# Attention: the maxima's rows written to and read from HBM on ScalarE's queue instead of SyncE's

## What was changed

The write of the maxima's rows is issued by ScalarE directly behind its own copy of them, and the read by ScalarE six heads later, each with its waits; SyncE's part is taken out.

```diff
--- before.py
+++ after.py
@@ -1214,6 +1214,13 @@
                     eng.wait_ge(mrow_ps, s + 2)
                     after(eng, mwrote, (s + 1) * 16)
                     nc.scalar.activation(e.a_mrow[0:MR, :], e.bank_b16[T_BANK][0:MR, 0:P], ACT.Copy).then_inc(mrow_done, 1)
+                    eng.wait_ge(mrow_done, s + 2)
+                    after(eng, mstack, (s + 1) * 16)
+                    nc.scalar.dma_start(e.bounce_m, e.a_mrow[0:MR, :]).then_inc(mwrote, 16)
+                if h == at["mrow"] + 7 and live(s + 1):
+                    eng.wait_ge(mwrote, (s + 2) * 16)
+                    nc.scalar.dma_start(qs[STACK:STACK + M_ROWS, (par + 1) % 4, :, :].rearrange("c h t -> c (h t)"),
+                                        e.bounce_m.rearrange("(c g) q -> c (g q)", c=PIECES)).then_inc(mstack, 16)
                 if cross and h == at["operand"][0] + 1 and live(s + 4):
                     b = s + 4
                     eng.wait_ge(qk_ps, b + 1)
@@ -1390,14 +1397,6 @@
                         for c in range(PIECES):
                             k0 = (r * PIECES + c) * AD
                             eng.dma_start(ks[k0:k0 + AD, q4, :, :].rearrange("d h t -> d (h t)"), e.bounce[v1, 1, r].rearrange("(d h) t -> d (h t)", h=AH)).then_inc(stacked, 16)
-            if live(s + 1):
-                b = s + 1
-                eng.wait_ge(mrow_done, b + 1)
-                after(eng, mstack, b * 16)
-                eng.dma_start(e.bounce_m, e.a_mrow[0:MR, :]).then_inc(mwrote, 16)
-                eng.wait_ge(mwrote, (b + 1) * 16)
-                eng.dma_start(qs[STACK:STACK + M_ROWS, (par + 1) % 4, :, :].rearrange("c h t -> c (h t)"),
-                              e.bounce_m.rearrange("(c g) q -> c (g q)", c=PIECES)).then_inc(mstack, 16)
             if live(s + 4):
                 b = s + 4
                 for i in range(NQK):
```

## The program it belongs to

```python
def _L1_attn_a_ref(x, wq, bq, wk, bk, wv, bv, wo, bo):
    q = x @ wq.T + bq
    k = x @ wk.T + bk
    v = x @ wv.T + bv
    ...
    q, k, v = (split(q), split(k), split(v))
    scores = jnp.einsum('bhqd,bhkd->bhqk', q, k) * scale
    attn = jax.nn.softmax(scores, axis=-1)
    out = jnp.einsum('bhqk,bhkd->bhqd', attn, v)
    out = out.transpose(0, 2, 1, 3).reshape(bs, seq_len, EMBED_DIM)
    return out @ wo.T + bo
```

## Baseline

| what | before |
|---|---|
| time, median of 3 runs (lowest to highest) | 4012.26 us (4009.45 to 4013.9) |
| the profiled execution, and its span | 4016.89 us, 4015.0 us |
| PE busy (share of the span) | 3756.2 us (94%) |
| DVE, ACT, POOL busy | 2971.7 us (74%), 2183.1 us (54%), 1544.1 us (38%) |
| PE busy in a stretch of rope, plain, cross attention | 195.73 of 200 us, 284.81 of 300 us, 595.02 of 600 us |
| ACT busy in the same stretches | 129.21 us, 193.07 us, 440.69 us |
| DMA share in the same stretches | 0.46, 0.47, 0.13 |
| chain that ended last: PE, DMA, "DMA bounce_m<-arena" alone | 57%, 13%, 9% |

### One profiled run, no edit

How to read it: one execution, slowest core, us unless ns; L and a number is a source line. 1 busy time by engine, 2 the same in 40 slices (tenths; PEclk the granted TensorE clock), 3 DMA queues, 4 the chain that set the end, 5 groups by cost and what they waited for, 6 DMA issues and landing times.

```text
span 4015.0 us, 94371 instructions
## 1 busy us (share of the span) xinstructions
PE 3756.2 (94%) x28272; PEld 2542.4 (63%) x28272; DVE 2971.7 (74%) x7803; ACT 2183.1 (54%) x4713; POOL 1544.1 (38%) x2997
## 2 busy tenths in 40 slices
PE   6999999799997999998999799999879999999998
PEld 4777777698884656556888655555563444444438
DVE  3777777588876888865888677788548888888855
ACT  4666666333322666664333156666643777777775
POOL 2344344365444555533444444444252122112106
PEclk8999999799996999988999889999986999999999
DMA  4111111122214444431222244444111111111101
GB/s 128 54 42 53 53 42 53 43 78 81 84 64 89 90 93 93 89 67 54 85 84 82 68 94 89 92 95 97 22 25 40 33 34 29 33 34 32 31 9 42
DMA packets 129908, 251.06 MB, mean 63 GB/s; under 512 B 25333, under 2 KB 105117, under 8 KB 105501
## 3 DMA queue, kind: packets, MB, share of 16 engines
q1 hardware_dynamic: 125380, 245.77, 23.8%
q10 hardware_dynamic: 4288, 2.24, 0.2%
HBM read 208.75 MB, written 39.19 MB: 62 GB/s over the span
## 4 chain that ended last, share of the span: by engine, by line
PE 57%; DMA 13%; DVE 4%; issue 3%; SPq 1%; ACT 1%; POOL 1%; DVEq 0%; ACTq 0%; POOLq 0%
PE bank L642 12%; PE bank L1109 10%; DMA bounce_m<-arena 9%; PE bank L1094 9%; PE bank L1077 6%; PE bank L653 6%; PE bank L1080 3%; DMA arena<-bounce_m 2%; PE bank L1154 2%; DVE arena L1274 1%; PE bank L1173 1%; DMA bounce<-arena 1%; SPq L1392 1%; PE bank L228 1%; PE bank L1142 1%
## 5 line engine op out<-in xcount | busy, mean ns | idle before, releaser
L1204 ACT ACTIVATE arena<-bank 128x512 f32<-128x512 f32 x2048 | 1155.4, 597 | 631.5 <-PE bank L1094 604.8
L1276 DVE TENSOR_REDUCE arena<-bank 128x2 f32<-128x512 f32 x1024 | 683.4, 681 | 254.5 <-PE bank L1080 238.9
L1094 PE MATMUL bank<-arena 75*128 75x256 bf16 x4096 | 798.7, 277 | 45.8 <-DMA arena<-bounce_m 39.6
L1274 DVE TENSOR_REDUCE arena<-bank 128x1 f32<-128x512 f32 x1024 | 663.8, 686 | 158.4 <-PE bank L1077 149.5
L1109 PE MATMUL bank<-arena 128*32 128x256 f32 x8192 | 659.4, 398 | 3.3 <-ACT arena L1212 2.8
L642 PE MATMUL bank<-arena,w 128*128 128x256 f32 x2304 | 567.2, 386 | 5.5 <-POOL arena L813 4.1
L1094 PEld LDWEIGHTS bank<-arena 75*128 75x128 bf16 x4096 | 387.7, 99 | 265.5 <-ACT arena L1204 59.1
L193 POOL TENSOR_TENSOR ln_rstd<-ln_var,neg_half 128x2 f32<-128x2 f32 x256 | 179.3, 700 | 800.3 <-DVE ln_var L188 796.9
L696 ACT ACTIVATE arena<-bank 128x512 f32<-128x512 f32 (+1 forms) x320 | 177.9, 556 | 564.1 <-PE bank L642 529.4
L642 PEld LDWEIGHTS bank<-arena,w 128*128 128x128 f32 x2304 | 416.1, 192 | 62.0 <-issue 7.9
L1080 PE MATMUL bank<-arena 72*128 72x256 bf16 x2048 | 416.6, 290 | 34.0 <-DMA arena<-bounce 27.9
(11 more groups left out here) (159 smaller groups left out, 5841.0 us busy)
## 6 DMA issues: line engine op xcount, KB each, us to landing
arena<-bounce_s SPq DMA_DIRECT2D x64, 1024.0 KB, 4.7
arena<-bounce SPq DMA_DIRECT2D x288, 192.0 KB
arena<-bounce SPq DMA_DIRECT2D x576, 64.0 KB
arena<-bounce_f SPq DMA_DIRECT2D x32, 1024.0 KB, 4.6
bounce<-arena SPq DMA_DIRECT2D x160, 192.0 KB, 2.1
x_res<-L_attn_a_x SPq DMA_DIRECT2D x4, 1024.0 KB, 9.8
out<-x_res SPq DMA_DIRECT2D x32, 128.0 KB, 1.7
bounce_m<-arena SPq DMA_DIRECT2D x96, 24.0 KB, 7.8
```

Of the source, the lines that this page charges most:

```text
L1094: x = nc.tensor.matmul(bank[ST + (h * UH + m) % 2][:, t * T:(t + 1) * T], kk, qs[0:STACK + M_ROWS, u4, h, :], start=True, stop=True)
L1204: nc.scalar.activation(weights[:, w0:w0 + 2, :].rearrange("p t q -> p (t q)"), bank[ST + (h * UH + m) % 2][:, :], ACT.Exp).then_inc(exp_do ...
L1274: o = nc.vector.tensor_reduce(e.a_max[:, u, h * J + m:h * J + m + 1], src[:, :], X, ALU.max)
L1276: o = nc.vector.tensor_reduce(e.a_max[:, u, h * J:(h + 1) * J], src[:, :].rearrange("p (t k) -> p t k", k=T), X, ALU.max)
```

## On the chip

Change in run time: +1.5%.

The changed kernel takes 4072.13 us (median of 4 runs, 4056.95 to 4085.14) against 4010.86 us of the kernel before: ratio 1.0152, 95% interval 1.0115 to 1.0189. It is slower by some 60 us. Its four runs order themselves by TensorE's mean granted clock: 4056.95 us at 0.938, 4069.03 at 0.935, 4075.23 at 0.934, 4085.14 at 0.930. The profiled execution is the first of them, 40.1 us of span above that of the kernel before. The latter took 4016.89 us, more than any of the kernel's four timed runs (4007.18 to 4013.9), so the two profiles show about two thirds of the loss.

The account below looks back on a forecast made before the run. The prediction took PE as the pace-maker in the attention layers, held at step starts by late maxima's rows. From 4012 us it took 40 us of removed waits and added 10 us for ScalarE: 3982 us, between 3962 and 4016.

Parts of the forecast that it names:

- PE sets the pace, and waits 39.6 us for the maxima's rows: Attention layers, step's start: PE's first scores matmul waits 39.6 us in 34 waits, the most the change can remove directly.
- The write on its own queue lands in 2 to 5 us, because what holds it is the order of SyncE's queue, and sharing the DMA engines with the copies costs little: Write of the maxima's rows: on ScalarE's queue, not behind SyncE's stacked copies, it lands in 2 to 5 us.
- The read can be issued six heads later at no wait: Read on ScalarE at head 11: issued 2.9 us earlier than before, so nearly all 39.6 us of PE's waits go.
- Two issues per step, each at most 0.31 us, cost about 0.1 us a step after overlap: ScalarE in 96 steps: two added issues and a short wait for its own copy, mostly absorbed, about 10 us.
- SyncE, no longer held, writes the operand pieces earlier, put at nothing: SyncE's queue: freed of the wait, it can write the first operand's pieces earlier, priced at nothing.
- The way by which it could come out slower: Rope and plain steps: DMA backlog holds the write, ScalarE stands 2.9 us at head 11; about 4140 us, slower 0.15.
- The gain that was hoped for: Whole kernel: from 4012 to 3982 us, faster by over 0.2% with chance 0.74.

## Looking back

### Why the prediction was wrong

**The main cause.** ScalarE, which works in order, now stops at the place where it issues the read, until the write has landed. That holds back its exponentials (88.8 us in 36 waits), PE runs out of scores banks (54.2 us in 43 waits, up to 2.8 us each), and behind some of these stops TensorE's granted clock falls to one half, in the step looked at for some 14 us. In the rope and the plain layer PE's busy time grew by 47.2 us, of 54.5 us that the two lost. The change cost 1.52% in all. Put into the kernel before with no transfer moved, this wait alone cost 1.04%; with the read given back to SyncE and the write left on ScalarE's queue the ratio was 0.9967, and with both on ScalarE's queue but the read three heads later in these two layers 0.9965.

Point by point:

- *PE sets the pace, and waits 39.6 us for the maxima's rows:* right. These waits went away with the change.
- *The write on its own queue lands in 2 to 5 us, because what holds it is the order of SyncE's queue, and sharing the DMA engines with the copies costs little:* this is the step that failed. It landed in 8.3 and 7.8 us (median) in the rope and the plain layer, against 8.9 and 8.7 us on SyncE's queue. With the stacked keys' copies cut to one head of 16, same queue and same number of packets, the median was 2.4 and 2.2 us; with only a third of the write's rows sent it was still 8.2 and 7.6 us. The copies under way hold the write, whichever queue it is on. The 1.4 us from which the delay was reckoned is the landing in the cross layer, where no keys are stacked in a step, so it could not tell the queue's order from the engines' load. By the Trainium skill, page "DMA: Bandwidth & Descriptors", section "Issuing engines are not separate DMA queues", transfers that different engines start run on the same 16 DMA engines, and starting them on several engines saves only the issue time; these landings agree. The same page's section "Queues, rings and completion order" has each DMA engine go round between its queues and drain a whole packet, typically 9 to 17 descriptors, from one before it turns to the next. It also has a transfer's semaphore increment land only after every earlier write of that DMA engine, across its queues. Both are in line with a shorter write that lands no sooner; no run here tells them apart.
- *The read can be issued six heads later at no wait:* failed with it. The gap between the two places is about 6.5 us, less than the median landing.
- *Two issues per step, each at most 0.31 us, cost about 0.1 us a step after overlap:* too much. The row of the write's issues on SyncE has 0.31 us as the median and 0.91 us as the longest; on ScalarE write and read took 0.32 and 0.24 us. In the cross layer, where the write lands in 1.4 us and ScalarE never stands, 32 steps with both issues took 861.3 us against 860.7 us, 0.02 us a step.
- *SyncE, no longer held, writes the operand pieces earlier, put at nothing:* no run shows a loss from it. With SyncE just as free and only the read three heads later in the rope and the plain layer, the ratio was 0.9965.
- *The way by which it could come out slower:* named rightly, a backlog in the DMA engines that makes ScalarE stand where it issues the read, but given a small chance (0.15) and a wrong size. It was to cost about 2 us in each of 64 steps and end at 4140 us. ScalarE stood 36 times, 2.5 us each, and PE lost only 12.2 us more to these waits than before (54.2 against 42.0 us).
- *The term that was missing:* the clock. Waits were summed as if each cost its own length. In one step a stop of 1.60 us was followed by a granted clock of 0.50 up to about 2423 us of the trace, 15 us behind it. In the kernel before, a wait of 2.06 us for the read was followed by 0.50 for 12 us, so the 39.6 us need not have been the most that there was to gain. The Trainium skill's page "TensorE: Matmul & The Clock Gate", section "Part 1: The HAM clock gate", has these two levels, 1.2 and 2.4 GHz, in its table of states; the windows around that stop agree, with 0.50 and 1.00 and mixtures only where it changes.

The gain that was hoped for did not come in the other runs either. With the read given back to SyncE, and with it three heads later on ScalarE in the two layers, ScalarE's stand was gone and the kernel was 0.3% faster than before, in the first case with an interval that reaches 1.0. The write landed late in both, and PE went back to waiting for the read (30.8 and 53.0 us).

Open: which part of the DMA engines holds the write behind another queue's copies; whether the changed kernel's loss beyond that of the wait alone (1.52% against 1.04%; 0.95% with a third of the write sent, at the same stand of ScalarE) has a cause of its own; which of PE's stops are followed by a fall of the clock, since with that third of the write a stand of 89.9 us came, in one execution, with a granted clock of 0.96 in both layers, against 0.94 and 0.87 in the changed kernel; and the 15.0 us that the changed kernel saves outside the attention stretches. Of these, 11.1 lie ahead of the rope layer's first second scores (1251.3 us, 1262.4 before), but with the wait alone added, and no transfer moved, they also began at 1254.2 us.

### What to carry to other kernels

Before a transfer's wait is moved onto an engine that computes in order, compare the transfer's landing under load, in that stage, with the gap that the new place leaves; a median over several layers (5.5 us here) can hide two groups (8 and 1.4 us). Another issuing engine's queue does not take a small transfer past a large backlog: here only fewer bytes ahead of it did (about 8 us to 2.4 and 2.2 us). And where TensorE sets the pace, do not only sum its waits, but look at the granted clock behind them: in the changed kernel PE waited 12.2 us more for the rows and the exponentials, and was busy 36.2 us longer with the same matmuls. Such a reading of one execution is no measure of the loss, as the clock differs from one to the next; the medians are.

### What the runs showed of the hardware that was not expected

With a stop of about 2 us at the start of each step, TensorE ran at half its clock for most of the cross layer: with 58.6 us of waits in 29 steps the layer was 519.8 us longer (mean granted clock 0.62, from 0.99), with no more work in it, and without them it was back at 860.1 us. The write's landing hardly changed when its packets were cut from 112 to 48 on an otherwise idle queue (8.2 against 8.3 us in the rope layer), but fell to 2.4 us when the copies on the other queue kept their packets and lost bytes.
